# Splitting the sum of a one-hot between GpSimd and VectorE, with the iota in PSUM

## What was changed

The buffer of a one-hot grows from 13 tiles to 19: six tiles for partial sums lie before the 13. GpSimd adds the one-hot's tiles 1 to 6 to its tiles 7 to 12 and writes the six sums there. VectorE then reduces seven tiles (the six sums and tile 0, which lies behind them) in place of 13. This reduce moves one group later, behind `add_sums`. The comparison reads the iota from PSUM (a bank of `pC`) in place of SBUF, where VectorE has copied it once.

```diff
+        HALF = J // 2
+        hot_pairs = work[:, 0:RING * (HALF + J) * WS].rearrange("p (s j n) -> p s j n", j=HALF + J, n=WS)
+        onehot32 = hot_pairs[:, :, HALF:, :]
...
+        iota1_ps = pC[:, 1, 0:W]
...
+            def add_pairs(slot, n, used):
+                pool.wait_ge(onehot_ready, n + 1)
+                wait_if(pool, hot_summed, used)
+                pool.sem_inc(hot_turn, 1)
+                pool.tensor_tensor(hot_pairs[:, slot, 0:HALF, 0:W], onehot32[:, slot, 1:1 + HALF, 0:W],
+                                   onehot32[:, slot, 1 + HALF:J, 0:W], ALU.add).then_inc(pairs_added, 1)
+
+            for g in range(RING):
+                add_pairs(g, g, 0)
+            with pool.Fori(1, G // RING) as k:
+                for i in range(RING):
+                    add_pairs(i, k * RING + i, k * RING + (i - RING + 1))
...
+            dve.tensor_copy(iota1_ps, window_iota[:, :]).then_inc(iota1_made, 1)
...
             def make_onehot(slot, cols, used):
                 wait_if(dve, sums_ready, used)
+                wait_if(dve, pairs_added, used)
                 shape = [P, J, W]
-                dve.tensor_tensor(onehot32[:, slot, :, 0:W], window_iota[:, :].unsqueeze(1).to_broadcast(shape),
+                dve.tensor_tensor(onehot32[:, slot, :, 0:W], iota1_ps.unsqueeze(1).to_broadcast(shape),
                                   cols.unsqueeze(2).to_broadcast(shape), ALU.is_equal).then_inc(onehot_ready, 1)
 
             def sum_onehot(slot, n, used):
-                dve.wait_ge(onehot_ready, n + 1)
+                dve.wait_ge(pairs_added, n + 1)
                 wait_if(dve, sums_turned, used)
-                    dve.tensor_reduce(hot_sum[:, slot, :], onehot32[:, slot, :, 0:W].rearrange("p j n -> p n j"), AX.X,
+                    dve.tensor_reduce(hot_sum[:, slot, :], hot_pairs[:, slot, 0:HALF + 1, 0:W].rearrange("p j n -> p n j"), AX.X,
                                       ALU.add).then_inc(hot_summed, 1)
...
                     make_onehot(i, group_cols(dst_w, g), g - RING + 1)
-                    sum_onehot(i, g, g - RING + 1)
                     if not first or i >= 2:
                         add_sums(i % 2, load_base(dve, g - 2), g - 2)
+                    if not first or i >= 1:
+                        sum_onehot((i - 1) % RING, g - 1, g - RING + 1)
```

More of the change, by code:

```diff
@@ L143, in build @@
         work = sb("work", [P, 4 * J * P])
-        onehot32 = work[:, 0:RING * J * WS].rearrange("p (s j n) -> p s j n", j=J, n=WS)
+        HALF = J // 2
+        hot_pairs = work[:, 0:RING * (HALF + J) * WS].rearrange("p (s j n) -> p s j n", j=HALF + J, n=WS)
+        onehot32 = hot_pairs[:, :, HALF:, :]
         rowsT = work[:, 0:J * P].rearrange("p (j e) -> p j e", e=P)
@@ L238, in build @@
         hot_summed = sem("hot_summed")
+        hot_turn = sem("hot_turn")
+        pairs_added = sem("pairs_added")
+        iota1_made = sem("iota1_made")
         sums_ready = sem("sums_ready")
@@ L442, in _ @@
                                pattern=[[-1, P]], channel_multiplier=1).then_inc(const_made, 1)
-            pool.memset(work[:, 0:RING * J * WS].rearrange("p (t n) -> p t n", n=WS)[:, :, W:WS], 0.0) \
+            pool.memset(work[:, 0:RING * (HALF + J) * WS].rearrange("p (t n) -> p t n", n=WS)[:, :, W:WS], 0.0) \
                 .then_inc(margin_cleared, 1)
@@ L452, in _ @@
             pool.memset(QK[:, N:NPAD], 0.0).then_inc(qk_padded, 1)
+            def add_pairs(slot, n, used):
[9 more added lines that the diff above has]
+                    add_pairs(i, k * RING + i, k * RING + (i - RING + 1))
             pool.wait_ge(base_ready, 1)
             wide = load_wide(pool)
+            with pool.If(wide > 0):
+                with pool.Fori(0, G * NW) as n:
+                    add_pairs(0, n + WIDE, n + WIDE)
             def mean_features(c):
@@ L1076, in _ @@
             dve.wait_ge(zeroed, 1)
+            dve.wait_ge(iota1_made, 1)
             def make_onehot(slot, cols, used):
                 wait_if(dve, sums_ready, used)
+                wait_if(dve, pairs_added, used)
                 shape = [P, J, W]
-                dve.tensor_tensor(onehot32[:, slot, :, 0:W], window_iota[:, :].unsqueeze(1).to_broadcast(shape),
+                dve.tensor_tensor(onehot32[:, slot, :, 0:W], iota1_ps.unsqueeze(1).to_broadcast(shape),
                                   cols.unsqueeze(2).to_broadcast(shape), ALU.is_equal).then_inc(onehot_ready, 1)
             def sum_onehot(slot, n, used):
-                dve.wait_ge(onehot_ready, n + 1)
+                dve.wait_ge(pairs_added, n + 1)
                 wait_if(dve, sums_turned, used)
                 with nc.allow_low_precision(reason="counts of at most 13"):
-                    dve.tensor_reduce(hot_sum[:, slot, :], onehot32[:, slot, :, 0:W].rearrange("p j n -> p n j"), AX.X,
+                    dve.tensor_reduce(hot_sum[:, slot, :], hot_pairs[:, slot, 0:HALF + 1, 0:W].rearrange("p j n -> p n j"), AX.X,
                                       ALU.add).then_inc(hot_summed, 1)
@@ L1136, in _ @@
                 edge_round(k)
+            sum_onehot((G - 1) % RING, G - 1, G - RING + 1)
             for g in range(G - 2, G):
```

## The program it belongs to

```python
sums = segment_sum(edge_feats, idx_dst, n_nodes)          # edge_feats: 206250 x 128, float32
counts = segment_sum(ones(n_edges), idx_dst, n_nodes)
mean_edge = sums / maximum(counts, 1.0)[:, None]
out = concatenate([node_feats, mean_edge, global_feats[batch]], axis=1)
h = softplus(out @ W.T) - log(2)                          # x = x + h
```

## Where the time went without the edit

| What | Before |
|---|---|
| Median of three runs (lowest to highest) | 2640.01 us (2639.6 to 2641.14) |
| Time of the profiled execution | 2635.95 us |
| Span of the profile | 2634.2 us |
| Rounds with node tiles | from about 139 to 391 us, one per 10.08 us |
| Busy in the 100 us from 200 us on | TensorE 90.44, its weight loads 76.23, VectorE 96.57, ScalarE 26.51, GpSimd 0.00 us |
| Granted clock and DMA there | 1.00; DMA engines 0.94 busy at 338 GB/s |
| Chain that ended last, whole span | POOL 51%, issue 23%, PE 12%, DMA 7%, ACT 3%, DVE 2% |

### Profiler output for the unedited kernel

One profiled execution on the slowest core, in us unless ns is written; L12 is line 12 of the kernel. 1 busy time (PEld: TensorE's weight loads), 2 busy tenths in 40 slices (PEclk: granted clock), 3 DMA queues, 4 the chain that ended last, 5 costly groups with the idle time before them and its releaser, 6 DMA issues.

```text
span 2634.2 us, 40357 instructions
## 1 busy us (share of the span) xinstructions
PE 2188.8 (83%) x12399; PEld 2061.8 (78%) x12400; DVE 1413.7 (54%) x2295; ACT 632.6 (24%) x1445; POOL 1612.8 (61%) x1676
## 2 busy tenths in 40 slices
PE   1788985478888888888888888888888888888885
PEld 1677773268888888888888888888888888888884
DVE  2699996634444444444444444444444444444443
ACT  0522226322222222222222222222222222222221
POOL 1000006477777777777777777777777777777731
PEclk7799996555555555555555555555555555555555
DMA  7699970122222222222222222222222221222213
GB/s 157 218 337 336 341 286 23 38 54 54 53 52 53 53 53 53 53 53 52 53 53 53 53 53 52 53 53 52 53 53 53 53 53 53 53 53 53 52 32 86
DMA packets 129310, 226.66 MB, mean 86 GB/s; under 512 B 61856, under 2 KB 87621, under 8 KB 129285
## 3 DMA queue, kind: packets, MB, share of 16 engines
q0 software_dynamic: 51584, 105.75, 15.3%
q1 hardware_dynamic: 77701, 120.60, 14.2%
HBM read 219.83 MB, written 6.40 MB: 86 GB/s over the span
## 4 chain that ended last, share of the span: by engine, by line
POOL 51%; issue 23%; PE 12%; DMA 7%; ACT 3%; DVE 2%; SPq 1%; ACTq 0%; DVEq 0%; POOLq 0%
POOL rows L494 51%; PE pB L561 7%; DMA rows<-h_table,srcs 3%; DMA X<-in_x_dram 2%; DMA rows<-h_table 2%; PE pA L680 1%; PE pD L713 1%; PE pA L571 1%; ACT onehot L819 1%; ACT onehot L848 1%; ACT onehot L808 1%; ACT rows L934 0%; PE pD L585 0%; PE pC L579 0%; SPq L357 0%
## 5 line engine op out<-in xcount | busy, mean ns | idle before, releaser
L494 POOL DMA_INDIRECT rows<-h_table,srcs x1612 | 1523.3, 945 | 516.0 <-issue 516.0
L713 PEld LDWEIGHTS pD<-work,rows 128*128 128x128 f32 x3224 | 747.7, 333 | 6.7 <-DVE work L1310 1.3
L713 PE MATMUL pD<-work,rows 128*128 128x56 f32 x3224 | 730.8, 402 | 1.1 <-DVE work L1310 1.1
L680 PE MATMUL pA<-ident,rows 128*128 128x128 f32 x1612 | 462.9, 430 | 258.7 <-DMA rows<-h_table,srcs 255.6
L979 ACT ACTIVATE work<-pA 128x512 f32<-128x512 f32 x496 | 256.6, 517 | 1583.5 <-PE pA L680 1583.5
L680 PEld LDWEIGHTS pA<-ident,rows 128*128 128x128 f32 x1612 | 315.9, 239 | 294.7 <-issue 258.5
L688 PE MATMUL pB<-QK,work 128*128 x1612 | 356.7, 420 | 0.7 <-ACT work L979 0.7
L688 PE MATMUL pC<-QK,work 128*128 x1612 | 356.7, 420 | 0.7 <-ACT work L979 0.7
L688 PEld LDWEIGHTS pB<-QK,work 128*128 128x128 f32 x1612 | 351.3, 333 | 1.1 <-issue 1.1
L688 PEld LDWEIGHTS pC<-QK,work 128*128 128x128 f32 x1612 | 351.3, 333 | 1.1 <-issue 1.1
L464 POOL TENSOR_TENSOR work<-sums_norms,rows 128x625 f32<-128x625 f32 x10 | 14.9, 1490 | 405.2 <-ACT rows L902 404.9
(11 more groups left out here) (151 smaller groups left out, 1572.3 us busy)
## 6 DMA issues: line engine op xcount, KB each, us to landing
rows<-in_edge_attr_dram SPq DMA_DIRECT2D x124, 832.0 KB, 6.3
rows<-h_table,srcs POOLq DMA_INDIRECT x1612
X<-in_x_dram SPq DMA_DIRECT2D x1, 3125.0 KB
h_table<-rows SPq DMA_DIRECT2D x10, 312.5 KB
rows<-h_table SPq DMA_DIRECT2D x10, 312.5 KB
out_dram<-rows SPq DMA_DIRECT2D x10, 312.5 KB
srcs<-in_src_dram SPq DMA_DIRECT2D x124, 6.5 KB, 1.6
QK<-in_dst_dram SPq DMA_DIRECT2D x1, 799.5 KB, 12.8
```

What stands on the lines that cost most here:

```text
L494: pool.indirect_dma_start(out=rows[:, slot, j, :], out_offset=None, in_=h_table, in_offset=bass.IndirectOffsetOnAxis(ap=srcs[:, slot, j:j ...
L680: mm = pe.transpose(pA[:, 0, a * P:(a + 1) * P], rows[:, rows_slot, j, :], ident[:, :])
L713: mm = pe.matmul(agg_ps, rows[:, rows_slot, j, :], probs[:, j, :], start=(j == 0), stop=(j == J - 1))
```

## On the chip

Change in run time: -0.26%.

The kernel takes 2633.69 us (median of nine runs, 2629.24 to 2634.47), and the kernel before took 2639.86 us beside it (2639.06 to 2641.64). The ratio is 0.9974 with a 95% interval of 0.9963 to 0.9984: about 6 us faster.

The account below looks back on a forecast made before the run. The prediction took TensorE and ScalarE to bound the first stage's node rounds; 2 to 4 us gained elsewhere in that stage, against 0 to 2.5 us lost, made about 2 us less: 2638 us, between 2630 and 2646 us.

Parts of the forecast that it names:

- The first stage is bound by TensorE and ScalarE, not by VectorE, the busiest engine.: First stage: TensorE and ScalarE close the 25 node rounds, 252 of some 285 us, though VectorE is busy 96.57 of 100.
- The rounds without node tiles give back 2 to 4 us.: First stage, rounds without node tiles: at most TensorE's 4.5 us of waits for one-hots come back, counted as 2 to 4.
- The new order costs up to 0.1 us in one tight group of each node round, 0 to 2.5 us.: Node rounds: the next one-hot, behind `add_sums` and the reduce, loses up to 0.1 us, 25 times, 0 to 2.5 us.
- VectorE's reduce gets 0.65 us shorter, and GpSimd takes 0.8 us a group, is idle there and keeps up.: First stage, each group: VectorE's reduce goes from 1409 to some 760 ns; idle GpSimd takes some 0.8 us and keeps up.
- The sum ends with the first stage.: Whole kernel: the first stage's gain and loss sum to about 2 us less, no change that matters.
- The strongest way to the other side: First stage: GpSimd's additions slow VectorE's chain by 0.5 us, 12 us over 25 rounds, about 2652 us; slower by over 0.2%: 0.18.

## Looking back

### Why the prediction was right on what bounds the first stage and wrong on the sum

It forecast 2638 us, 2 us less, and the kernel gained about 6 us (2633.69 against 2639.86 us). The time lies in its range of 2630 to 2646 us, but by luck: most of the gain comes by a way that it didn't consider. It gave most chance, 0.62, to a change within 0.2% and 0.2 to a faster kernel; measured is 0.26% faster, with an interval of 0.16 to 0.37%.

- **The first stage is bound by TensorE and ScalarE, not by VectorE, the busiest engine.** Right. VectorE's busy time in the 100 us from 200 us on fell from 96.57 to 73.33 us, while a node round went from 10.08 to 10.14 us.
- **The rounds without node tiles give back 2 to 4 us.** Right in kind, and just short of the range: 1.8 us. TensorE's waits for one-hots fell from 4.5 to 2.5 us.
- **The new order costs up to 0.1 us in one tight group of each node round, 0 to 2.5 us.** Right: the group went from 2.05 to 2.11 us, and 24 rounds gave back 1.46 us. Without GpSimd's additions, and so with the sum of thirteen tiles in that place, the stage ended 16.6 us later. The two terms together left 0.3 us at the end of the first stage, where the forecast had about 2 us.
- **VectorE's reduce gets 0.65 us shorter, and GpSimd takes 0.8 us a group, is idle there and keeps up.** Near: the reduce went from 1409 to 841 ns, 0.57 us less, and an addition takes 897 ns.
- **The sum ends with the first stage.** This step failed: it has no term for what lies behind. The update stage follows, in which ten chunks of nodes get their new features X, with the same instructions in both kernels. After running its additions GpSimd starts some 0.1 us later there in each chunk from the third on, 1.10 to 1.13 us after ScalarE's reciprocal of the counts starts in place of 1.01 to 1.03 us, and the stage went from 116.1 to 110.3 us.
- **The strongest way to the other side, GpSimd slowing VectorE's operations in the first stage,** didn't come about: the comparison takes 905 ns against 909 ns. The engines do get in each other's way, but in the update stage, and the change lessened it.

The main cause of the measured gain: in the update stage VectorE's last Newton step, a multiplication of 125 x 5 numbers for the normalisation, had begun 0.01 to 0.10 us behind GpSimd's multiplication in six of ten chunks and was held to its end, 1.2 to 1.5 in place of 0.17 us; with GpSimd 0.1 us later it begins first in five of these six. Of the kernel's 6.8 us in the traces, 5.8 us lie in that stage, 0.3 us in the first, and 0.7 us behind both, which is within the spread of the runs. With the kernel before and nothing but an unused semaphore raised twice on GpSimd ahead of that multiplication, the gain was the same (ratio 0.9975 against 0.9974). With the change and an unused semaphore raised four times on VectorE ahead of that step, it was gone (2638.3 us against 2636.11 us for the kernel before on that chip); by an estimate from one chunk, 0.39 us later in each of ten, the semaphores themselves make up some 4 us of that at most. GpSimd's additions alone, with nobody reading them, gave 5.1 us.

TensorE's clock has a small part in it. TensorE's transposes on the way from chunk to chunk took 1.30 us at a granted clock of 0.50 and 0.75 us at 1.00. Between the second and the eighth update of X the kernel gained 7.28 us, and the transposes 0.73 us of that. Where they took 1.30 us in both kernels, a chunk went from 9.73 to 8.58 us, and with only GpSimd delayed by two semaphores from 9.72 to 8.63 us, so the order gives 1.1 us a chunk without the clock. From the first to the eighth update of X it is 57.27 in place of 64.46 us, a gain of 7.2 us, of which 1.4 us went back behind it, where VectorE is held to the end of GpSimd's memset.

What stays open is why running the loop of additions makes GpSimd's later start slower. Its first chunk, outside a loop, starts after 0.91 us in both kernels; only in the loop do they differ. Code of similar size that is never run left it at 1.03 us, additions that are run gave 1.12 us, and VectorE's part of the change without them 1.02 us. Whether it is the place of the loop's instructions in memory, which that code need not have matched, or what was run, wasn't told apart.

### What to carry to other kernels

When a change gives an idle engine work, read the stages behind it too: look for operations of two engines that start within a tenth of a microsecond of each other, because a change elsewhere can turn their order round, as the additions in the first stage did here. A tiny VectorE operation on two SBUF operands on the critical chain is worth ordering ahead of a long GpSimd operation on purpose: here two semaphores in GpSimd's loop did all that this change did. And the busiest engine need not bound a stage: VectorE, busy for 96.57 of 100 us, still waited 0.2 us for TensorE in a round, and 23 us less of work brought nothing in those rounds.

### What the runs showed of the hardware that was not expected

- An operation of 125 x 5 elements with two operands in SBUF took 0.17 us alone and 0.9 to 1.5 us where it was held beside a GpSimd operation on 128 x 625. It ended with GpSimd's, and a lead of 0.02 us was enough to be spared (464.52 us for VectorE, 464.54 us for GpSimd in one chunk after).
- A single-operand VectorE `tensor_scalar` on 125 x 5 was held 7.7 to 10.0 us, to the end of GpSimd's memset. The Trainium skill (SBUF — State Buffer, section "Who interferes with whom") says that issue order decides who blocks and counts `tensor_scalar` among the operations that can take the shared pair; these runs agree with both. Operations of two SBUF operands on 125 x 5 that began during the same memset were not held (0.15 to 0.17 us).
- In the first stage GpSimd's additions ran beside VectorE's sums without slowing them much: thirteen tiles took 1427 ns beside the additions and 1409 ns without. The comparison of two SBUF operands stayed at 912 against 909 ns, and there each addition begins behind a comparison and ends ahead of the next, so these two never ran side by side.
- The same GpSimd loop started its first multiplication 0.1 us later (1.12 in place of 1.03 us after the reciprocal's start) when additions stood and ran ahead of it in its program. The cause stays open.
